# A fused attention and feed-forward kernel: the tile norm as a two-tensor operation, two weight groups split within the attention, VectorE sums in the last pair, and a loop of 24 pairs

## The chip, the cores and the metric

The kernel runs on one core of a Trainium2 chip. The metric is the device time of one execution in microseconds. The kernel before took 3695.54 us (median of three runs, 3692.19 to 3699.18).

## The reference

A pre-norm transformer block on x of shape (8, 1024, 256), all in float32. `ln` is the plain normalisation without gain.

```python
def attn(x):                       # x is ln(x) already; it is normalised once more
    xn = (x - mean) / sqrt(var + 1e-5) * gamma
    q, k, v = xn @ Wq, *split(xn @ Wkv, 2)          # 16 heads of 64
    q, k = rotary(q) * 64 ** -0.5, rotary(k)
    kt = einsum('bhnd,hde->bhne', k, W_bilinear)
    return (softmax(q @ kt.T) @ v) @ Wo
def ffn(x):
    h = gelu(layer_norm(x, ln1) @ ternary(w1).T + b1)     # exact gelu, 1024 wide
    return layer_norm(h, ln2) @ ternary(w2).T + b2
x = x + attn(ln(x)); x = x + ffn(ln(x))
```

`ternary(w)` scales w by the mean of |w|, rounds, clips to -1..1 and scales back.

## The kernel before

Three parts follow each other: `prologue`, `attention`, `feed_forward`.

The attention works on 64 pairs (8 batches of 8 pairs; a pair is two heads). Every engine runs the same order by hand, `span(k, t, b)`, in which pair t is attended while pair t+1's row maxima and pair t+2's projections are made. Pairs -2 and -1 only prepare. `pairs` writes spans -2, -1 and 0 straight, then a hardware loop whose body is eight spans, seven turns (pairs 1 to 56), then pairs 57 to 63 straight. A span has four quarters q. In each, TensorE makes four key tiles' scores for two heads (L641, L645, L649, L653) between maximum scores of the next pair (L692), then in quarters 0 and 1 the projections K and Q (L737), in quarter 2 the values (L754), in quarter 3 the bilinear keys (L778) and the transposed negated maxima (L782), and last attn_out (L812). In quarters 0 and 2 the sums of the probabilities are multiplied with ones (L698). TensorE's queue runs in this order; a wait holds all that stands behind it.

ScalarE makes the exponentials (L456) and the high parts of split numbers. VectorE reduces the maxima (L583), rotates (L571, L573; two halves are swapped by DMA on SP's queue in between), makes low parts (q_lo, L593) and inverts the sums (L513). GpSimd adds the probabilities up, seven sums for each half of a pair (L395, in order; the first adds two tiles of `prob`), finishes the rotations (L401), multiplies z (L406).

Each span with `has_tile` also normalises one tile of 128 rows of the next batch: statistics on VectorE at the end of the span before (L517), the power on GpSimd (L417), the norm itself on VectorE in quarter 2 (L527):

```python
nc.vector.tensor_scalar(xn[:, :], xin[u][:, :], xmv[:, 0:1], xrs[:, 0:1], ALU.subtract, ALU.mult)
```

TensorE transposes it (L761) behind the values and ahead of L698. The parts go to HBM and come back once per batch.

Wq, Wk and Wv come in four groups. The prologue loads all four, splits groups 0 and 1 on ScalarE and VectorE, 2 and 3 on ScalarE and GpSimd (L94, L88) into the memory of `prob`, and stores all in HBM (L75); the attention loads group after group. The attention begins with constants on GpSimd and VectorE (L502 to L507), for which all engines wait. In pair 63 VectorE also makes the ternary weights: row sums (L550) in quarter 0, two times three passes in quarters 1 and 2, the low part of Wo in quarter 3.

Of the kernel before, what the change touches and what calls it, by code (L numbers as in the profile page):

```python
# [6 lines left out]
F = mybir.dt.float32  # L7
# [21 lines left out]
def prologue(nc, x, wqkv, wbil, gamma, cos_in, ident_in, w_scr, XT, W, WB, stage, tables, ident, gam, w_out):  # L29
# [3 lines left out]
    with ExitStack() as ctx:  # L33
        sb = lambda n, s, d: ctx.enter_context(nc.sbuf_tensor(n, s, d))
        sem = lambda n: ctx.enter_context(nc.semaphore(n))
        raw = sb("w_raw", [P, GROUPS, KT, GW], F)
# [9 lines left out]
        x_in, w_in = [sem(f"x0_in{u}") for u in two], [sem(f"w0_in{g}") for g in range(GROUPS)]  # L46
# [3 lines left out]
        w_hi, w_lo, w_lo_pool, wb_made, pow_const = (sem(n) for n in ("w0_hi", "w0_lo", "w0_lo_pool", "wb0_made", "pow0_const"))  # L50
# [4 lines left out]
        parts = [W[0][:, :, :, :], W[1][:, :, :, :], stage[0], stage[1]]  # L55

        @blk.sync
        def _(sp):
            for u in two:
                sp.dma_start(xin[u][:, :, :], xv[u]).then_inc(x_in[u], 16)  # L60
            sp.dma_start(ident[:, :], ident_in).then_inc(small_in, 16)
            sp.dma_start(gam[:, :], gamma).then_inc(small_in, 16)
            for g in two:
                sp.dma_start(raw[:, g, :, :], wv[g]).then_inc(w_in[g], 16)
            sp.wait_ge(cleared, 1)
            for e in two:
                sp.dma_start(braw[e * DH:(e + 1) * DH, :, e * DH:(e + 1) * DH],
                             wbil.rearrange("(g e) d c -> e d g c", e=2)[e]).then_inc(b_in, 16)
            sp.dma_start(tables, cos_in).then_inc(table_in, 16)
            for g in range(2, GROUPS):  # L70
                sp.dma_start(raw[:, g, :, :], wv[g]).then_inc(w_in[g], 16)
            for g in range(GROUPS):
                sp.wait_ge(w_hi, g + 1)
                sp.wait_ge(w_lo if g < 2 else w_lo_pool, g % 2 + 1)
                sp.dma_start(w_scr[g], parts[g].bitcast(F)).then_inc(w_out, 16)  # L75
            sp.wait_ge(table_in, 16)

        @blk.gpsimd
        def _(pool):
# [6 lines left out]
            for g in range(2, GROUPS):  # L86
                pool.wait_ge(w_hi, g + 1)
                nc.gpsimd.tensor_tensor(parts[g][:, 1], raw[:, g, :, :], parts[g][:, 0], ALU.subtract).then_inc(w_lo_pool, 1)  # L88

        @blk.scalar  # L90
        def _(act):
            def weights(g):
                act.wait_ge(w_in[g], 16)
                nc.scalar.activation(parts[g][:, 0], raw[:, g, :, :], ACT.Copy).then_inc(w_hi, 1)  # L94
# [13 lines left out]
            for g in range(2, GROUPS):  # L108
                weights(g)

        @blk.vector
        def _(dve):
# [24 lines left out]
            def weights(g):  # L137
                dve.wait_ge(w_hi, g + 1)
                nc.vector.tensor_tensor(parts[g][:, 1], raw[:, g, :, :], parts[g][:, 0], ALU.subtract).then_inc(w_lo, 1)
# [22 lines left out]
QUADS = 4  # L162
RING = 8
# [19 lines left out]
def attention(nc, x, xt_scr, w_scr, z_scr, w_out, XT, W, V, WB, prob, space, ident, gam, alpha, ffn_in, ffn_parts, next_loads):  # L183
    with ExitStack() as ctx:
# [36 lines left out]
        exped, x_red, added = per_head("probs_made"), per_head("max_reduced"), sem("probs_added")  # L221
# [11 lines left out]
        ffn_sum, ffn_total, ffn_scaled, tern_made, wo_made = (sem(f"ffn_{n}") for n in ("sums", "total", "scaled", "ternary", "wo_split"))  # L233
        w_in, xt_in = [sem(f"w_in2{u}") for u in two], sem("xt_in2")
        blk = ctx.enter_context(nc.Block())
        CONSTS = 8
# [8 lines left out]
        def pairs(eng, span):  # L245

            for t in (-2, -1, 0):
                span(t, t, t // PAIRS)
            loops = (T - 3) // PAIRS
            with eng.Fori(0, loops) as i:  # L250
                for c in range(1, PAIRS + 1):
                    span(c, PAIRS * i + c, i + c // PAIRS)
            for t in range(PAIRS * loops + 1, T):
                span(t, t, t // PAIRS)

        def has_tile(k):
            return k <= T - PAIRS
# [12 lines left out]
        def _(sp):  # L270
# [44 lines left out]
            def span(k, t, b):  # L315
# [20 lines left out]
                if proj:  # L336
# [3 lines left out]
                    if has_tile(k):  # L340
# [23 lines left out]
                if attn:  # L364
                    store_z(t, 0)
            pairs(sp, span)
# [3 lines left out]
            for u in two:  # L370
                wait(sp, x_stored[u], 16 * ((T - PAIRS + 4 - u) // 2))
# [3 lines left out]
        def _(pool):  # L375
# [5 lines left out]
            pool.wait_ge(const, CONSTS)  # L381

            def add(t, n):
                half, j = n // 8, n % 8
                if j == 0:
# [22 lines left out]
            def span(k, t, b):  # L408
                attn, prep, proj = has(k)
                for q in range(QUADS):  # L410
                    for jj in range(4):
                        if attn:
                            add(t, 4 * q + jj)
# [14 lines left out]
        def _(act):  # L428
            for s in exped + hi_made + [v_copied, nm_hi, z_copied, x_hi]:
                act.sem_inc(s, CREDIT)  # L430
            act.wait_ge(const, CONSTS)
# [7 lines left out]
            def span(k, t, b):  # L439
# [4 lines left out]
                for q in range(QUADS):  # L444
# [27 lines left out]
                    if k == T - 1 and q == 1:  # L472
# [25 lines left out]
        def _(dve):  # L498
            for s in x_red + cos_made + sin_made + lo_made + [negm_made, nm_lo, inv_made, x_stats, x_aggr, x_var, x_normed, x_lo]:
                dve.sem_inc(s, CREDIT)  # L500
            for nm in NM:
                nc.vector.memset(nm[:, :].bitcast(F), 0.0).then_inc(const, 1)  # L502
            nc.vector.memset(negm[:, :], 0.0).then_inc(const, 1)
            nc.vector.memset(onesr[:, :].bitcast(F), 0.0).then_inc(zeroed, 1)
            dve.wait_ge(zeroed, 1)
            for e in two:
                nc.vector.memset(onesr[e * DH:e * DH + 2, :].bitcast(F), 1.0).then_inc(const, 1)  # L507
            dve.wait_ge(const, CONSTS)
# [15 lines left out]
            def normalise(t, u):  # L524
                wait(dve, x_rs, t + 3)
                wait(dve, x_turned, t + 2)
                nc.vector.tensor_scalar(xn[:, :], xin[u][:, :], xmv[:, 0:1], xrs[:, 0:1], ALU.subtract, ALU.mult).then_inc(x_normed, 1)  # L527
# [17 lines left out]

            def last_weights(q):
                if q == 0:
                    dve.wait_ge(raw_in, 48)
                    for m in two:
                        nc.vector.tensor_reduce(rowabs[:, m:m + 1], f_raw[m], axis=AX.X, op=ALU.add,  # L550
                                                apply_absolute_value=True).then_inc(ffn_sum, 1)
                if q == 1:
# [5 lines left out]
                if q == 2:  # L558
                    ternary(1)
                if q == 3:  # L560
# [14 lines left out]
            def span(k, t, b):  # L575
                attn, prep, proj = has(k)
                u = k % 2
                for q in range(QUADS):
# [11 lines left out]
                    if q == 1:  # L590
# [4 lines left out]
                        if proj:  # L595
                            rotate(t, Q)
                    if q == 2 and has_tile(k):
                        normalise(t, u)
                        x_low(t, u)
                    if q == 2 and attn:  # L600
                        invert(t, 0)
                    if k == T - 1:
                        last_weights(q)
                    if q == 3:
# [14 lines left out]
                        if has_tile(k):  # L619
# [6 lines left out]
        def _(pe):  # L626
            for s in s_made + x_made + pv_made + proj_made + [v_made, kt_made, nm_turned, l_made, x_turned]:
                pe.sem_inc(s, CREDIT)
            pe.wait_ge(const, CONSTS)

# [64 lines left out]
            def sums(t, h):  # L695
                for e in two:
                    wait(pe, added, 14 * t + 7 * h + 7)
                    nc.tensor.matmul(M[rows(e), :], ones[:, :], psums[h][:, e, :], start=True, stop=True).then_inc(l_made, 1)  # L698

            def span(k, t, b):  # L700
# [5 lines left out]
                order = [(xp, wp, c) for xp, wp in ((0, 0), (1, 0), (0, 1)) for c in range(KT)]  # L706
                for q in range(QUADS):
# [55 lines left out]
                    if k == T - 1 and q == 1:  # L763
# [52 lines left out]
            sums(T - 1, 1)  # L816
# [335 lines left out]
def build(nc, a, out):  # L1152
# [4 lines left out]
    with ExitStack() as ctx:  # L1157
# [24 lines left out]
        with ExitStack() as inner:  # L1182
            WB = sb("wb_blocks", [P, PAIRS, P], F, inner)
            prob = sb("prob", [P, RING, 2, HALF], F, inner)
            held = prob[:, :, :, :].rearrange("p a b c -> p (a b c)").bitcast(R)
            stage = [held[:, u * 2 * KT * GW:(u + 1) * 2 * KT * GW].rearrange("p (a t c) -> p a t c", a=2, t=KT) for u in range(2)]
            prologue(nc, a["x"], a["wqkv"], a["wbil"], a["gamma"], a["tables"], a["ident"], w_scr, XT, W, WB, stage,
                     space[:, 0:2 * N], ident, gam, w_out)
            attention(nc, a["x"], xt_scr, w_scr, z_scr, w_out, XT, W, V, WB, prob, space, ident, gam, alpha,
# [44 lines left out]
```

## Time and profile before

| | us |
|---|---|
| runs, median of 3 | 3695.54 |
| the profiled execution | 3700.11 |
| its span, first to last instruction | 3698.3 |
| TensorE busy | 3555.3 (96%) |
| VectorE busy | 3004.4 (81%) |
| GpSimd busy | 2802.3 (76%) |
| ScalarE busy | 1721.3 (47%) |
| granted TensorE clock, mean | 0.987 |

A row of a timeline has the start in us from the span's beginning, the time taken, engine, line, operation, what is written <- what is read, the shape and the count of equal instructions merged; in brackets is the engine's idle time before it and what released it. "issue" means that nothing in the profile was waited for. DVE is VectorE, ACT ScalarE, POOL GpSimd, PE TensorE, SP the queue that issues DMAs. The attention lies between about 28 and 3143 us, the feed-forward part behind it.

### The profile page before, as it was taken

The numbers are of one execution on the slowest core, as the hardware profiler recorded it, in microseconds if no ns is written. First come the engines' busy times: TensorE is split into PE (matmuls) and PEld (weight loads), VectorE is DVE, ScalarE is ACT, GpSimd is POOL, SyncE is SP. The second block draws the span as 40 slices with busy tenths as digits, with TensorE's granted clock in tenths as the row PEclk, the third lists the DMA queues.
The fourth block names the chain that finished last, engine by engine and source line by source line (L and its number), as shares of the span: only waits on it lengthen the run. The fifth ranks groups of instructions, "written<-read, shape, count | busy, mean of one in ns | idle before, by whom it ended". The sixth has DMA issues, their size and how long they took to land. (4 is left out here: it accounts for less than half of the span.)

```text
span 3698.3 us, 71178 instructions
## 1 busy us (share of the span) xinstructions
PE 3555.3 (96%) x22112; PEld 2317.5 (63%) x22112; DVE 3004.4 (81%) x4391; ACT 1721.3 (47%) x3202; POOL 2802.3 (76%) x1417
## 2 busy tenths in 40 slices
PE   5999999999999999999999999999999997899999
PEld 3665655565566556665665566556656664788888
DVE  5888878887888888888888788878887776799998
ACT  1444444444444444444444444444444443455555
POOL 2888888888898888888888888888888888122222
PEclk7999999999999999999999999999999999899999
DMA  4111211121112111211121112111211002333332
GB/s 178 55 61 64 71 50 61 58 77 59 61 59 79 61 61 59 81 61 62 58 81 61 58 58 78 61 61 56 81 61 57 36 35 65 91 94 96 99 94 72
DMA packets 202446, 256.44 MB, mean 69 GB/s; under 512 B 17872, under 2 KB 143312, under 8 KB 197584
## 3 DMA queue, kind: packets, MB, share of 16 engines
q1 hardware_dynamic: 192848, 243.47, 19.3%
q10 hardware_dynamic: 9216, 8.39, 0.6%
q8 instruction: 177, 2.90, 0.3%
q14 instruction: 205, 1.68, 0.1%
HBM read 119.94 MB, written 61.87 MB: 49 GB/s over the span
## 5 line engine op out<-in xcount | busy, mean ns | idle before, releaser
L395 POOL TENSOR_TENSOR prob_sum<-prob_sum,prob 128x1024 f32<-128x1024 f32 x768 | 1896.6, 2470 | 307.6 <-ACT prob L456 271.2
L456 ACT ACTIVATE prob<-scores 128x512 f32<-128x512 f32 x2048 | 1087.1, 598 | 929.5 <-PE scores L653 907.7
L583 DVE TENSOR_REDUCE row_max<-max_scores 128x1 f32<-128x512 f32 x1536 | 1010.2, 686 | 330.8 <-PE max_scores L692 309.7
L812 PE MATMUL attn_out<-prob,v 128*64 128x512 f32 x4096 | 930.3, 596 | 0.0
L641 PE MATMUL scores<-q_hi,k_hi 64*128 64x512 f32 x2048 | 820.6, 403 | 5.6 <-issue 5.6
L653 PE MATMUL scores<-neg_max,ones_rows 64*128 64x512 f32 x2048 | 794.9, 390 | 6.9 <-issue 6.7
L645 PE MATMUL scores<-q_hi,k_lo 64*128 64x512 f32 x2048 | 795.8, 391 | 0.0
L649 PE MATMUL scores<-q_lo,k_hi 64*128 64x512 f32 x2048 | 794.4, 390 | 0.0
L812 PEld LDWEIGHTS attn_out<-prob,v 128*64 128x64 f32 x4096 | 285.9, 137 | 557.1 <-issue 556.0
L692 PE MATMUL max_scores<-k_hi,q_hi 64*128 64x512 f32 x1536 | 549.6, 411 | 12.0 <-DVE k_lo L617 5.6
L641 PEld LDWEIGHTS scores<-q_hi,k_hi 64*128 64x128 f32 x2048 | 376.0, 184 | 259.1 <-issue 213.8
L513 DVE RECIPROCAL sum_inverted<-shared 128x512 f32<-128x512 f32 x128 | 428.8, 3350 | 39.0 <-PE shared L698 38.8
L653 PEld LDWEIGHTS scores<-neg_max,ones_rows 64*128 64x128 f32 x2048 | 377.3, 185 | 41.5 <-issue 9.3
L649 PEld LDWEIGHTS scores<-q_lo,k_hi 64*128 64x128 f32 x2048 | 377.2, 185 | 32.6
L645 PEld LDWEIGHTS scores<-q_hi,k_lo 64*128 64x128 f32 x2048 | 377.0, 185 | 21.9
L395 POOL TENSOR_TENSOR prob_sum<-prob 128x1024 f32<-128x1024 f32 x128 | 306.9, 2398 | 82.8 <-ACT prob L456 82.2
L946 POOL TENSOR_TENSOR up_scale<-veps_b,halfpow 128x1 f32<-128x1 f32 x64 | 35.1, 549 | 426.5 <-DVE up_biased L1075 402.3
L583 DVE TENSOR_REDUCE row_max<-shared 128x1 f32<-128x512 f32 x512 | 348.3, 680 | 0.3 <-PE shared L692 0.3
L437 ACT ACTIVATE z_stage<-attn_out 128x512 f32<-128x512 f32 x128 | 76.5, 598 | 553.8 <-PE attn_out L812 553.8
L401 POOL TENSOR_TENSOR rows<-rows 128x1024 f32<-128x1024 f32 x128 | 305.0, 2383 | 27.2 <-DMA rows<-rows 21.4
L692 PEld LDWEIGHTS max_scores<-k_hi,q_hi 64*128 64x128 f32 x1536 | 265.4, 185 | 30.5 <-DVE row_max L583 8.3
L737 PE MATMUL shared<-xt_batch,w_group 128*128 128x512 f32 x768 | 216.0, 417 | 19.1 <-DVE ones_rows L507 18.8
(130 smaller groups left out, 5017.4 us busy)
## 6 DMA issues: line engine op xcount, KB each, us to landing
rows<-rows SPq DMA_DIRECT2D x512, 128.0 KB, 2.0
w_group<-w_parts SPq DMA_DIRECT2D x30, 1536.0 KB, 6.9
attn_normalised<-z_stage SPq DMA_DIRECT2D x128, 256.0 KB, 2.0
v<-attn_normalised SPq DMA_DIRECT2D x64, 512.0 KB, 4.1
x_turned_parts<-x_tile_parts SPq DMA_DIRECT2D x52, 256.0 KB, 2.7
xt_batch<-x_turned_parts SPq DMA_DIRECT2D x7, 1792.0 KB, 10.4
x_in<-in_x SPq DMA_DIRECT2D x64, 128.0 KB, 3.7
out_y<-result ACTq DMA_DIRECT2D x64, 128.0 KB, 1.7
```

The costliest lines, as they stand in the source:

```text
L395: nc.gpsimd.tensor_tensor(psums[half][:, :, :], a, prob[:, n % RING, :, :], ALU.add).then_inc(added, 1)
L401: nc.gpsimd.tensor_tensor(rot[x][:, :], rot[x][:, :], swapped[x][:, :], ALU.add).then_inc(rot_made[x], 1)
L456: nc.scalar.activation(prob[:, n % RING, e, :], S[e][n % 2][:, :], ACT.Exp).then_inc(exped[e], 1)
L513: nc.vector.reciprocal(inv[:, :], M[:, :]).then_inc(inv_made, 1)
L583: nc.vector.reduce_max(mx[1 - u][:, e, n // 2, n % 2:n % 2 + 1], bank_of(e, jj)[:, :], axis=AX.X)\
L641: nc.tensor.matmul(out, KH[u][rows(e), keys], QH[u][rows(e), q], start=True, stop=False)
L645: nc.tensor.matmul(out, KL[u][rows(e), keys], QH[u][rows(e), q], start=False, stop=False)
L649: nc.tensor.matmul(out, KH[u][rows(e), keys], QL[u][rows(e), q], start=False, stop=False)
L653: nc.tensor.matmul(out, onesr[rows(e), :], NM[u][rows(e), q], start=False, stop=True).then_inc(s_made[e], 1)
L692: nc.tensor.matmul(bank_of(e, jj)[:, :], QH[v][rows(e), tile * P:(tile + 1) * P], KH[v][rows(e), cols(part)], start=True, stop=True).then_ ...
L737: last = nc.tensor.matmul(out, w[:, wp, kt, base:base + P], XT[:, xp, kt, cols(c)], start=m == 0, stop=m == len(order) - 1)
L812: nc.tensor.matmul(O[rows(e), :], V[k // 2 % 2][:, j, col:col + DH], prob[:, n % RING, e, :], start=j == 0, stop=j == 7).then_inc(pv_made[ ...
```

## The change

1. `BODY` is 24 pairs: two turns (pairs 1 to 48), and pairs 49 to 63 straight.
2. The norm is a `scalar_tensor_tensor` whose second tensor is the power, broadcast along the row.
3. `has_tile` ends with pair 53 instead of 56.
4. The prologue splits groups 0 and 1 alone. Groups 2 and 3 are loaded behind them (into V[1] and the end of `prob`), split at the beginning of the attention on ScalarE and GpSimd, and stored by SP at the end of span -2. VectorE's constants move to quarter 2 of span -2, and the waits for them to span -1.
5. In pair 63 VectorE makes the seven sums of the second half (`add_last`). The row sums move to quarter 3 of pair 62, ahead of the negated maximum; the ternary passes and Wo move to quarters 0 and 1 of pair 63.

```diff
+BODY = 3 * PAIRS
-            loops = (T - 3) // PAIRS
+            loops = (T - 3) // BODY
             with eng.Fori(0, loops) as i:
-                for c in range(1, PAIRS + 1):
-                    span(c, PAIRS * i + c, i + c // PAIRS)
+                for c in range(1, BODY + 1):
+                    span(c, BODY * i + c, i * (BODY // PAIRS) + c // PAIRS)
         def has_tile(k):
-            return k <= T - PAIRS
+            return k < T - PAIRS - 2
...
-                nc.vector.tensor_scalar(xn[:, :], xin[u][:, :], xmv[:, 0:1], xrs[:, 0:1], ALU.subtract, ALU.mult)
+                nc.vector.scalar_tensor_tensor(xn[:, :], xin[u][:, :], xmv[:, 0:1], xrs[:, 0:1].to_broadcast([P, DIM]),
+                                               ALU.subtract, ALU.mult)
...
# prologue, sync
-            for g in range(2, GROUPS):
-                sp.dma_start(raw[:, g, :, :], wv[g]).then_inc(w_in[g], 16)
-            for g in range(GROUPS):
+            for g in two:
+                sp.dma_start(late[g], wv[2 + g]).then_inc(late_in[g], 16)
+            for g in two:
                 sp.wait_ge(w_hi, g + 1)
# attention, scalar and gpsimd, at the beginning
+            for g in two:
+                act.wait_ge(late_in[g], 16)
+                nc.scalar.activation(stage[g][:, 0], late[g], ACT.Copy).then_inc(late_hi, 1)
+            for g in two:
+                pool.wait_ge(late_hi, g + 1)
+                nc.gpsimd.tensor_tensor(stage[g][:, 1], late[g], stage[g][:, 0], ALU.subtract).then_inc(late_lo, 1)
# attention, sync, at the end of a span
+                if k == -2:
+                    for g in two:
+                        sp.wait_ge(late_lo, g + 1)
+                        sp.dma_start(w_scr[2 + g], stage[g].bitcast(F)).then_inc(w_out, 16)
+                    sp.wait_ge(zeroed, 6)
# vector, in span's quarter q
+                    if q == 2 and k == -2:
+                        constants()
                     if q == 2 and has_tile(k):
                         normalise(t, u)
                         x_low(t, u)
                     if q == 2 and attn:
                         invert(t, 0)
+                    if k == T - 2 and q == 3:
+                        row_sums()
                     if k == T - 1:
                         last_weights(q)
+                        for n in range(4 * q, 4 * q + 4):
+                            if n > 8:
+                                add_last(n)
+            def add_last(n):
+                for e in two:
+                    wait(dve, exped[e], 16 * (T - 1) + n + 1)
+                a = prob[:, 0, :, :] if n == 9 else psums[1][:, :, :]
+                ...
+                nc.vector.tensor_tensor(psums[1][:, :, :], a, prob[:, n % RING, :, :], ALU.add).then_inc(added_last, 1)
# tensor
+                if k == -1:
+                    pe.wait_ge(const, 3)
+                    pe.wait_ge(zeroed, 6)
```

## Rows read from the trace of the kernel before

**Rows 1.** Timeline of TensorE: where pairs 1, 9, 19, 20, 57, 58 begin.

```profile
141.29 0.50 PE L641 MATMUL scores<-q_hi,k_hi 64*128 64x512 f32 x1
...
522.07 0.49 PE L641 MATMUL scores<-q_hi,k_hi 64*128 64x512 f32 x1 [1.10 <-issue]
...
1002.54 0.50 PE L641 MATMUL scores<-q_hi,k_hi 64*128 64x512 f32 x1
...
1049.99 0.50 PE L641 MATMUL scores<-q_hi,k_hi 64*128 64x512 f32 x1
...
2817.09 0.50 PE L641 MATMUL scores<-q_hi,k_hi 64*128 64x512 f32 x1
...
2863.37 0.50 PE L641 MATMUL scores<-q_hi,k_hi 64*128 64x512 f32 x1
```

**Rows 2.** Timeline of TensorE, quarter 2 of loop pair 19.

```profile
1032.62 1.60 PE L754 MATMUL max_scores<-w_group,xt_batch 128*128 128x256 f32 x12
1034.76 0.44 PE L761 MATMUL max_scores<-ident,x_tile_normed 128*128 128x128 f32 x2 [0.54 <-DVE x_tile_normed L527]
1035.13 1.08 PE L698 MATMUL shared<-prob_sum,ones 128*64 128x512 f32 x4
```

**Rows 3.** Timeline of TensorE, quarter 2 of straight pair 59, without a tile.

```profile
2939.52 1.60 PE L754 MATMUL max_scores<-w_group,xt_batch 128*128 128x256 f32 x12
2941.05 1.08 PE L698 MATMUL shared<-prob_sum,ones 128*64 128x512 f32 x4
```

**Rows 4.** Timeline of VectorE, pair 19: q_lo and the norm.

```profile
1020.78 2.03 DVE L593 TENSOR_TENSOR q_lo<-rows,q_hi 128x1024 fp32r<-128x1024 f32 x1
...
1032.16 2.55 DVE L527 TENSOR_SCALAR x_tile_normed<-x_tile,x_mv,x_rs 128x256 f32<-128x256 f32 x1
```

**Rows 5.** Timeline of GpSimd beside them.

```profile
1020.43 1.29 POOL L406 TENSOR_TENSOR z_stage<-z_stage,sum_inverted 128x512 f32<-128x512 f32 x1
1021.67 5.82 POOL L395 TENSOR_TENSOR prob_sum<-prob_sum,prob 128x1024 f32<-128x1024 f32 x2
...
1029.81 2.39 POOL L395 TENSOR_TENSOR prob_sum<-prob_sum,prob 128x1024 f32<-128x1024 f32 x1
1032.16 2.39 POOL L395 TENSOR_TENSOR prob_sum<-prob 128x1024 f32<-128x1024 f32 x1
```

**Rows 6.** Two lines over all executions: shortest/median/longest in ns, first and last start.

```profile
L527 DVE TENSOR_SCALAR x_tile_normed<-x_tile,x_mv,x_rs x59: 400/2547/2603, 42.4 to 2799.3; 128x256 f32<-128x256 f32 x59
...
L593 DVE TENSOR_TENSOR q_lo<-rows,q_hi x64: 1211/2027/2883, 67.6 to 3063.6; 128x1024 fp32r<-128x1024 f32 x64
```

**Rows 7.** Timeline of TensorE at the start.

```profile
32.29 2.93 PE L737 MATMUL shared<-xt_batch,w_group 128*128 128x512 f32 x6 [18.77 <-DVE ones_rows L507]
...
37.77 1.65 PE L737 MATMUL shared<-xt_batch,w_group 128*128 128x512 f32 x6 [0.34 <-DVE rows L573]
...
50.76 0.76 PE L692 MATMUL max_scores<-k_hi,q_hi 64*128 64x512 f32 x1 [4.08 <-DVE k_lo L617]
```

**Rows 8.** Timeline of SP's queue, the prologue's last stores.

```profile
23.56 3.69 SPq L75 DMA_DIRECT2D w_parts<-prob  x2
```

**Rows 9.** Timeline of VectorE, the attention's first work.

```profile
35.58 0.43 DVE L517 BATCH_NORM_STATS2 x_stats<-x_tile 128x6 f32<-128x256 f32 x1 [3.34 <-DMA x_tile<-in_x]
```

**Rows 10.** Windows: length, busy time (count) per engine, granted clock, DMA share, GB/s.

```profile
21.00:32.00 11.00, 0.00 (x0) 0.00 (x0) 2.27 (x5) 0.84 (x1) 6.18 (x5) 0.50 1.01 430
```

**Rows 11.** Timeline of TensorE at the end of the attention.

```profile
3083.02 0.33 PE L782 MATMUL max_scores<-ident,neg_max_cols 128*128 128x128 f32 x1 [1.43 <-DVE neg_max_cols L609]
...
3112.07 1.79 PE L698 MATMUL shared<-prob_sum,ones 128*64 128x512 f32 x4 [3.38 <-POOL prob_sum L395]
...
3135.59 1.98 PE L698 MATMUL shared<-prob_sum,ones 128*64 128x512 f32 x4 [9.26 <-POOL prob_sum L395]
```

**Rows 12.** Timeline of VectorE in pair 63: row sums, an inverse.

```profile
3095.77 4.42 DVE L550 TENSOR_REDUCE ffn_row_rowabs<-rows 128x1 f32<-128x2048 f32 x2
...
3113.90 3.36 DVE L513 RECIPROCAL sum_inverted<-shared 128x512 f32<-128x512 f32 x1 [4.17 <-PE shared L698]
```

More of the change, by code:

```diff
@@ L26, with prologue @@
 ROUND = 1.5 * 2.0 ** 23
-def prologue(nc, x, wqkv, wbil, gamma, cos_in, ident_in, w_scr, XT, W, WB, stage, tables, ident, gam, w_out):
+def prologue(nc, x, wqkv, wbil, gamma, cos_in, ident_in, w_scr, XT, W, WB, late, late_in, tables, ident, gam, w_out):
     STEPS, ST = 2, 4
@@ L45, in prologue @@
         bank = [[ctx.enter_context(nc.psum_tensor(f"xt_bank{u}{k}", [P, ST * P], F)) for k in range(KT)] for u in two]
-        x_in, w_in = [sem(f"x0_in{u}") for u in two], [sem(f"w0_in{g}") for g in range(GROUPS)]
+        x_in, w_in = [sem(f"x0_in{u}") for u in two], [sem(f"w0_in{g}") for g in two]
         b_in, small_in, table_in, cleared = sem("b0_in"), sem("small0_in"), sem("tables0_in"), sem("wb0_cleared")
@@ L500, in _, with constants @@
                 dve.sem_inc(s, CREDIT)
[L501 to L508, printed above, removed]
+            def constants():
+                for nm in NM:
+                    nc.vector.memset(nm[:, :].bitcast(F), 0.0).then_inc(zeroed, 1)
+                nc.vector.memset(negm[:, :], 0.0).then_inc(zeroed, 1)
+                nc.vector.memset(onesr[:, :].bitcast(F), 0.0).then_inc(zeroed, 1)
+                dve.wait_ge(zeroed, 4)
+                for e in two:
+                    nc.vector.memset(onesr[e * DH:e * DH + 2, :].bitcast(F), 1.0).then_inc(zeroed, 1)
             def invert(t, h):
@@ L544, in ternary, with row_sums @@
                 nc.vector.tensor_scalar(f_tern[m], w, -ROUND, None, ALU.add).then_inc(tern_made, 1)
+            def add_last(n):
+                for e in two:
+                    wait(dve, exped[e], 16 * (T - 1) + n + 1)
+                a = prob[:, 0, :, :] if n == 9 else psums[1][:, :, :]
+                if n == 9:
+                    wait(dve, l_made, 4 * (T - 2) + 4)
+                else:
+                    dve.wait_ge(added_last, n - 9)
+                nc.vector.tensor_tensor(psums[1][:, :, :], a, prob[:, n % RING, :, :], ALU.add).then_inc(added_last, 1)
+            def row_sums():
+                dve.wait_ge(raw_in, 48)
+                for m in two:
+                    nc.vector.tensor_reduce(rowabs[:, m:m + 1], f_raw[m], axis=AX.X, op=ALU.add,
+                                            apply_absolute_value=True).then_inc(ffn_sum, 1)
             def last_weights(q):
                 if q == 0:
[L548 to L552, printed above, removed]
                     dve.wait_ge(ffn_total, 1)
@@ L693, in max_score, with sums @@
                                  start=True, stop=True).then_inc(x_made[e], 1)
-            def sums(t, h):
+            def sums(t, h, last=False):
                 for e in two:
-                    wait(pe, added, 14 * t + 7 * h + 7)
+                    if last and h:
+                        pe.wait_ge(added_last, 7)
+                    else:
+                        wait(pe, added, 14 * t + 7 * h + 7)
                     nc.tensor.matmul(M[rows(e), :], ones[:, :], psums[h][:, e, :], start=True, stop=True).then_inc(l_made, 1)
@@ L815, in _ @@
             wait(pe, inv_made, 2 * (T - 1) + 1)
-            sums(T - 1, 1)
+            sums(T - 1, 1, True)
 def feed_forward(nc, x, z_scr, kept, alpha, g1, b1, g2, b2, bias2, ident_in, out):
```

63 lines of the change are left out of this document (29 added, 34 removed).

## The prediction

> **What bounds the kernel now.** I read the timeline of TensorE first, because its queue runs in order and is never empty: one pair of heads begins with L641, and from one such start to the next the loop needs 47.45 us (1002.54 to 1049.99), the pairs that stand behind the loop without a tile to normalise 46.28 [rows 1]. The reader should look for what breaks this rhythm. First, the loop's jump back: from pair 1 to pair 57 are 2675.80 us, where 56 pairs of 47.45 would be 2657.20, so six jumps cost 18.60, 3.10 each; the row at 522.07 shows the engine idle for "issue", nothing that another engine owes it [rows 1]. Second, one stall in every pair with a tile: the transpose L761 waits for VectorE's x_tile_normed [rows 2].
>
> Then the timelines of VectorE and GpSimd over the same stretch, to see why that norm is late. It starts at 1032.16 and ends 2.55 us later, though the shortest of the 59 took 0.40 [rows 4, 6]. A GpSimd sum ends at 1032.20, the next runs 1032.16 to 1034.55, and the norm ends 0.16 behind that one [rows 4, 5]: it is held for the whole of a GpSimd instruction, and the median of 2.55 says that the other pairs go alike [rows 6].
>
> **1. The loop of 24 pairs.** It takes 48 pairs in two turns, one jump instead of six. Saved: 18.60 - 3.10 = 15.5. If a jump's price grew with the body (three times as long), the one would cost 9.3 and 9.3 would be saved; at best it costs no more than the idle of the row, 1.10, and 17.5 are saved [rows 1]. The trace has only bodies of eight pairs; I take 15.5, as the stall stands at the jump itself and the pairs between show none.
>
> The Trainium skill (Runtime: NRT & Kernel Launch, Instruction fetch mechanics) says that prefetch is sequential and that a taken branch to a target outside the window must fetch its page first. By it the price belongs to the jump and not to the length, which gives 15.5 rather than 9.3; the trace agrees as far as the idle at 522.07 goes [rows 1].
>
> Pairs 49 to 56 become straight code. A loop pair is 1.17 longer than a straight one without a tile. Of this the tile has 0.98 (L754 for max_scores to L698: 2.51 against 1.53 [rows 2, 3]); 0.2 is left for the loop's form. Five straight pairs with a tile save 0.2 each, 1.0. Pairs 54 to 56 lose their tile, which was for a batch that nobody reads, and save 1.17 each, 3.5. Together 4.5 (3.5 to 5).
>
> **2. The norm with two tensor operands.** It is done in 53 pairs (1 to 53) beside GpSimd's sums. What the stall is worth: of the 0.98, the two transposes need 0.37 [rows 2], so 0.61 is stall. Unheld, the norm would end before 1033, more than a microsecond ahead of L761, and TensorE would not wait: 53 x 0.61 = 32.3. But is it unheld? No row shows a scalar_tensor_tensor with two SBUF tiles beside a GpSimd sum. The nearest is q_lo (L593), a subtraction of two SBUF tiles: it starts at 1020.78 inside GpSimd's z_stage product, which ends at 1021.72, and ends at 1022.81; alone it took 1.21, here 2.03 [rows 4 to 6]. So it waited 0.94 and ran 1.09, and the GpSimd sum behind it grew (two in 5.82 against 2.39 for one [rows 5]). Two tensor operands are held just like the present form. I take that.
>
> When is the lock free? q_lo had waited long before its GpSimd instruction ended, and came next. The norm comes 0.04 us before the end of one sum, when the next has already started, and loses [rows 4, 5]. Both phases hang on TensorE's order in the quarters before the stall, which the change leaves as they are; so the new form should also lose to the sum that ends at 1034.55. Behind its release q_lo needed 1.09 for 1024 elements, so 256 need about 0.28 (an estimate from that row: a quarter of 1.07, and 0.02 that does not shrink), where the present form needs 0.16. The norm then ends 0.13 later, and TensorE with it: 53 x 0.13 = -7. Bounds: -7 and +32.3. I take -7.
>
> The Trainium skill (SBUF — State Buffer, Who interferes with whom) says that a VectorE instruction with two SBUF inputs contends with a GpSimd one that reads SBUF, and that the second to come waits until the first is done. By it this term is -7; if the rule did not cover this form, +32.3. The trace agrees for the subtraction, with 0.94 of waiting [rows 4, 5].
>
> **3. Two weight groups later.** Now the prologue ends with the store of the fourth group, issued by 27.25 [rows 8]; afterwards with the second group's. VectorE's zeros, which release the first matmul at 32.29 [rows 7], go to quarter 2 of pair -2, beside its waits for transfers. TensorE could start as soon as the prologue ends; but VectorE's first work, L517, waits for x_tile until 35.58 [rows 9], behind the stores in the DMA queue. Two stores of 1.57 MB at 430 GB/s [rows 10] are 7.3, and these move behind pair -2's transfers: rotations start 7.3 earlier. Then TensorE idles between the K and the Q projection, and its clock, which fell to 1.2 GHz while it idled before 32.29 (0.50 granted [rows 10]), may be low again: six of the projection's matmuls took 2.93 at the slow rate and 1.65 at the fast [rows 7], so twelve lose up to 2.6. The high and low parts of the late groups on ScalarE and GpSimd lie beside waits; their stores go out when the queue is empty, before pair -1's swaps. The first L692 of 50.76 [rows 7] comes 5 earlier (0 to 8). I take 5.
>
> **4. The last pair.** Now the last sums wait 9.26 for GpSimd, after 3.38 in the middle [rows 11]. VectorE takes seven of GpSimd's 14 adds; the nearest row is q_lo, as many elements, with 1.21 alone [rows 6], and GpSimd is done with its sums by then. The same seven held by GpSimd would be 2.03 each, 5 more. Against this, the row sums (4.42 [rows 12]) move ahead of the negated maximum in the pair before, and L782, which already waits 1.43 for that [rows 11], waits 4.4 more, with L812 queued behind it and pair 63 behind that. GpSimd's first sum of pair 63 then comes some 4 later, and one or two more of its sums meet a ternary pass, at about 1 each as in the sum behind q_lo [rows 5]: the first half's sums leave at 3118 instead of 3112 [rows 11]. VectorE follows with the inverse (3.36 [rows 12], from about 3121, when its ternary steps are done) and seven adds of 1.3 to 1.4, so the last L698 starts at 3134, against 3135.59 [rows 11]. Gain 1 (-4 to +5).
>
> **The sum.** 15.5 + 4.5 - 7 + 5 + 1 = 19. The profiled execution took 3700.1 (span 3698.3); 3681 there. The median of the runs is 3695.5, 4.6 less; from it 19 gives 3677. The rest, the feed-forward part, is untouched.
>
> **Rivals.**
> A. The norm is not held, or comes early enough to win the lock. For it: the norm comes only 0.04 us before the release that it misses [rows 4, 5]. Against it: q_lo, and that the present norm loses in nearly all pairs (median 2.55 [rows 6]). Then +32.3 instead of -7: 3695.5 - 58.3 = 3637.
> B. Slower: the new norm, once it has lost, loses to one more GpSimd sum (2.39 [rows 5]) before L761. Everything else saves 26, over 53 pairs 0.49 us each; a norm later than that by more turns the sign. With 2.39 + 0.13 in each pair: 3695.5 - 26 + 134 = 3803. Against it: both forms took the next release in every row seen.
> C. The change does too little: the jump costs 9.3, the start gains nothing and the tail loses 4: 9.3 + 4.5 - 7 - 4 = 3, 3693. For it: each of the three has its low bound there; against it: they are independent.
>
> **How the numbers follow.** Forecast 0.66, A 0.25, C 0.05, B 0.04. The forecast's own range is 3668 to 3688 (start and tail ±9 together). A measurement here tells 0.2% (7.4 us) from no change. To leave out no more than 2 in 10 the range must reach into A: 3632 to 3689. Faster: forecast and A, 0.91 less 0.01 at the edge, 0.90; same: C and that edge, 0.06; slower 0.04.
>
> **What would show it.** Right: one idle "issue" at L641 within the attention instead of six; L527's successor at 2.6 us or more, with L761's idle at about 0.67 against 0.54; the first L692 at about 46; L782 of pair 62 waiting near 6 us; the last L698 released by VectorE. Wrong: a norm of about 0.5 us and no idle at L761 (A); one near 5 us (B); the one jump well above 4.4 us.

## The result and the profile after

The changed kernel took 3681.72 us (median of seven runs, 3679.97 to 3685.34), the kernel before 3698.62 in seven runs beside it (3692.19 to 3699.67): ratio 0.9961, interval 0.9951 to 0.9970. It is faster by 0.39%, which is 14.4 us; the two medians lie 16.9 apart. The prediction was 3677, 19 faster, with a range of 3632 to 3689. The profiled spans are 3698.3 and 3679.1, 19.2 apart, so the trace can be laid beside the sum term by term.

In the changed kernel, called after from here on, before's L641 is L662, L692 is L713, L698 is L722, L754 is L781, L761 is L788, L782 is L809, L737 is L764; the norm L527 is L532.

TensorE's timeline, where pairs 0, 1, 20, 21, 25, 26, 49, 50, 57, 58, 62 and 63 begin, and one row inside pair 25:

```profile
85.55 0.50 PE L662 MATMUL scores<-q_hi,k_hi 64*128 64x512 f32 x1
135.09 0.50 PE L662 MATMUL scores<-q_hi,k_hi 64*128 64x512 f32 x1
...
1039.75 0.50 PE L662 MATMUL scores<-q_hi,k_hi 64*128 64x512 f32 x1
...
1087.34 0.50 PE L662 MATMUL scores<-q_hi,k_hi 64*128 64x512 f32 x1
...
1278.14 0.49 PE L662 MATMUL scores<-q_hi,k_hi 64*128 64x512 f32 x1 [0.21 <-issue]
...
1281.38 0.39 PE L662 MATMUL scores<-q_hi,k_hi 64*128 64x512 f32 x1 [1.51 <-issue]
...
1327.78 0.50 PE L662 MATMUL scores<-q_hi,k_hi 64*128 64x512 f32 x1
...
2422.88 0.50 PE L662 MATMUL scores<-q_hi,k_hi 64*128 64x512 f32 x1
...
2470.18 0.50 PE L662 MATMUL scores<-q_hi,k_hi 64*128 64x512 f32 x1
...
2798.19 0.50 PE L662 MATMUL scores<-q_hi,k_hi 64*128 64x512 f32 x1
...
2844.51 0.50 PE L662 MATMUL scores<-q_hi,k_hi 64*128 64x512 f32 x1
...
3029.66 0.50 PE L662 MATMUL scores<-q_hi,k_hi 64*128 64x512 f32 x1
...
3073.89 0.51 PE L662 MATMUL scores<-q_hi,k_hi 64*128 64x512 f32 x2
```

Against [rows 1], pair 1 starts 6.20 earlier and pair 57 18.90 earlier (2817.09 - 2798.19). So the start brought 6.2 and the stretch from pair 1 to pair 57 brought 12.7. Within it only one jump is left (1.51 of "issue" at 1281.38), and a loop pair is 47.59 long (1087.34 - 1039.75), 0.14 more than before's 47.45: every pair pays back a part of what was gained at the jumps. A straight pair with a tile takes 47.30 (49), one without 46.32 (57).

TensorE in quarter 2 of pair 20, against [rows 2]:

```profile
1069.83 1.60 PE L781 MATMUL max_scores<-w_group,xt_batch 128*128 128x256 f32 x12
1072.12 0.44 PE L788 MATMUL max_scores<-ident,x_tile_normed 128*128 128x128 f32 x2 [0.69 <-DVE x_tile_normed L532]
1072.49 1.08 PE L722 MATMUL shared<-prob_sum,ones 128*64 128x512 f32 x4
```

The norm on VectorE there, GpSimd beside it, and the norm over all executions (shortest, median, longest in ns), against [rows 4 to 6]:

```profile
1069.37 2.70 DVE L532 SCALAR_TENSOR_TENSOR x_tile_normed<-x_tile,x_mv,x_rs 128x256 f32<-128x256 f32 x1
```
```profile
1067.05 2.39 POOL L398 TENSOR_TENSOR prob_sum<-prob_sum,prob 128x1024 f32<-128x1024 f32 x1
1069.40 2.39 POOL L398 TENSOR_TENSOR prob_sum<-prob 128x1024 f32<-128x1024 f32 x1
```
```profile
L532 DVE SCALAR_TENSOR_TENSOR x_tile_normed<-x_tile,x_mv,x_rs x56: 472/2677/2721, 38.3 to 2641.5; 128x256 f32<-128x256 f32 x56
```

The norm arrives 0.07 before one GpSimd sum ends (1069.44), loses to the next, and ends 0.28 behind that one (1072.07 against 1071.79). Before, the ends lay 0.16 apart.

TensorE at the start, against [rows 7]:

```profile
21.86 2.90 PE L764 MATMUL shared<-xt_batch,w_group 128*128 128x512 f32 x6 [7.96 <-issue]
...
29.47 2.00 PE L764 MATMUL shared<-xt_batch,w_group 128*128 128x512 f32 x6 [2.17 <-DVE rows L589]
...
40.92 0.69 PE L788 MATMUL max_scores<-ident,x_tile_normed 128*128 128x128 f32 x2 [3.75 <-DVE x_tile_normed L532]
...
46.20 0.46 PE L713 MATMUL max_scores<-k_hi,q_hi 64*128 64x512 f32 x1 [1.50 <-DVE k_lo L640]
```

The first matmul is 10.4 earlier, the first L713 only 4.6. In between stands a wait of 3.75 for the norm of the first tile. Before, there was none; that norm on VectorE and TensorE behind it were:

```profile
42.42 2.05 DVE L527 TENSOR_SCALAR x_tile_normed<-x_tile,x_mv,x_rs 128x256 f32<-128x256 f32 x1
```
```profile
44.53 0.44 PE L761 MATMUL max_scores<-ident,x_tile_normed 128*128 128x128 f32 x2
```

VectorE's constants and that norm in after, and GpSimd beside it:

```profile
35.53 0.91 DVE L508 MEMSET neg_max<- 128x1024 f32 x1 [0.16 <-issue]
...
38.32 2.54 DVE L532 SCALAR_TENSOR_TENSOR x_tile_normed<-x_tile,x_mv,x_rs 128x256 f32<-128x256 f32 x1
```
```profile
38.24 2.34 POOL L404 TENSOR_TENSOR rows<-rows 128x1024 f32<-128x1024 f32 x1 [2.23 <-DMA rows<-rows]
```

TensorE in the last two pairs, against [rows 11], and VectorE's sums:

```profile
3068.41 0.47 PE L809 MATMUL max_scores<-ident,neg_max_cols 128*128 128x128 f32 x1 [5.60 <-DVE neg_max_cols L632]
...
3100.38 1.98 PE L722 MATMUL shared<-prob_sum,ones 128*64 128x512 f32 x4 [4.67 <-POOL prob_sum L398]
3117.15 1.08 PE L722 MATMUL shared<-prob_sum,ones 128*64 128x512 f32 x4 [1.45 <-DVE prob_sum L560]
```
```profile
3106.82 1.16 DVE L560 TENSOR_TENSOR prob_sum<-prob 128x1024 f32<-128x1024 f32 x1
3108.12 8.88 DVE L560 TENSOR_TENSOR prob_sum<-prob_sum,prob 128x1024 f32<-128x1024 f32 x6
```

Pairs 62 and 63 of before begin here:

```profile
3048.47 0.50 PE L641 MATMUL scores<-q_hi,k_hi 64*128 64x512 f32 x1
...
3086.86 0.51 PE L641 MATMUL scores<-q_hi,k_hi 64*128 64x512 f32 x2
```

Pair 62 is 44.23 long (3073.89 - 3029.66), against 38.39 before; the wait of 9.26 for GpSimd is down to 1.45, now for VectorE. The last sums start 18.44 earlier than before's, so the tail lost 0.46 of the 18.90. The feed-forward stage, untouched, gave the last 0.8.

### The profile page after: what moved, and what is told of

Its sections match the earlier page's. It is cut to its first block and busy times, and to the rows that moved or that the text cites. A ratio compares the mean times of both kernels' runs of the same rounds, so it can differ in the third digit from the quotient of the medians.

```text
span 3679.1 us, 69836 instructions
## 1 busy us (share of the span) xinstructions
PE 3552.7 (97%) x22106; PEld 2307.7 (63%) x22106; DVE 3004.0 (82%) x4377; ACT 1719.3 (47%) x3196; POOL 2786.8 (76%) x1407
## 5 line engine op out<-in xcount | busy, mean ns | idle before, releaser
L662 PE MATMUL scores<-q_hi,k_hi 64*128 64x512 f32 x2048 | 823.0, 404 | 1.7 <-issue 1.7
L713 PE MATMUL max_scores<-k_hi,q_hi 64*128 64x512 f32 x1536 | 548.4, 410 | 9.3 <-DVE k_lo L640 3.0
L662 PEld LDWEIGHTS scores<-q_hi,k_hi 64*128 64x128 f32 x2048 | 375.5, 184 | 255.4 <-issue 207.8
L973 POOL TENSOR_TENSOR up_scale<-veps_b,halfpow 128x1 f32<-128x1 f32 x64 | 35.2, 551 | 426.7 <-DVE up_biased L1102 402.8
L713 PEld LDWEIGHTS max_scores<-k_hi,q_hi 64*128 64x128 f32 x1536 | 265.1, 185 | 29.0 <-DVE row_max L599 7.6
L764 PE MATMUL shared<-xt_batch,w_group 128*128 128x512 f32 x768 | 216.5, 418 | 10.1 <-issue 8.0
## 6 DMA issues: line engine op xcount, KB each, us to landing
xt_batch<-x_turned_parts SPq DMA_DIRECT2D x7, 1792.0 KB, 10.4
```

Source lines behind the costliest of these rows:

```text
L662: nc.tensor.matmul(out, KH[u][rows(e), keys], QH[u][rows(e), q], start=True, stop=False)
L713: nc.tensor.matmul(bank_of(e, jj)[:, :], QH[v][rows(e), tile * P:(tile + 1) * P], KH[v][rows(e), cols(part)], start=True, stop=True).then_ ...
L764: last = nc.tensor.matmul(out, w[:, wp, kt, base:base + P], XT[:, xp, kt, cols(c)], start=m == 0, stop=m == len(order) - 1)
```

## Experiments

All ratios are to the kernel before, run beside them (medians 3697.17, 3696.98 and 3697.28 in the three groups). Differences to after are to its median of 3681.72. The medians of before in the three groups, and the 3698.62 beside after, lie up to 1.6 apart, so a difference to after of less than about 2 says nothing.

**The old norm in the new kernel.**

```diff
-                nc.vector.scalar_tensor_tensor(xn[:, :], xin[u][:, :], xmv[:, 0:1], xrs[:, 0:1].to_broadcast([P, DIM]),
-                                               ALU.subtract, ALU.mult).then_inc(x_normed, 1)
+                nc.vector.tensor_scalar(xn[:, :], xin[u][:, :], xmv[:, 0:1], xrs[:, 0:1], ALU.subtract, ALU.mult).then_inc(x_normed, 1)
```

> The changed kernel with the norm as it was, one tensor and two column scalars; all else as changed. Theory: both forms are held until the GpSimd sum beside them ends, and the new one then needs 0.13 us more; so the pair falls from 47.60 to 47.45 us, the idle time before the transpose from 0.68 to 0.54, and the whole is 53 x 0.13 = 7 us faster than the changed kernel (about 3675). Rival: the pair is 0.15 longer because the loop's body has 24 pairs; then the pair stays at 47.60 and the time at 3682.

3675.45 us, ratio 0.9943 (0.9929 to 0.9956): 6.3 faster than after (8.1 by the spans; 6.9 of it between pairs 1 and 57, the rest at the start). Its loop pairs are 47.47 long, so the 0.14 belong to the norm and not to the longer body. The two-operand form costs what the prediction charged it with.

**The norm on GpSimd, right behind its power.** It also waits there for the transposes of the tile before.

```diff
# gpsimd, behind the power
+                            wait(pool, x_rs, t + 3)
+                            ...
+                            wait(pool, x_turned, t + 2)
+                            ...
+                            nc.gpsimd.tensor_scalar(xn[:, :], xin[k % 2][:, :], xmv[:, 0:1], xrs[:, 0:1], ALU.subtract, ALU.mult)...
# vector, quarter 2
-                        normalise(t, u)
```

> The changed kernel with the norm on GpSimd, right behind its power, in GpSimd's own order, so that no VectorE instruction waits for its port. Theory: the whole idle time before the transpose is the wait for that port; it goes, some 0.75 us in each of 53 pairs, 40 us in all (about 3642), GpSimd's sums come about 0.7 later and still in time for the matmul with ones, which they now precede by about 2 us. Rival: GpSimd becomes late by that 0.7 and more; then the idle time stands before the matmul with ones and the time stays near 3680.

3633.26 us, ratio 0.9829 (0.9816 to 0.9843): 48.5 faster than after. TensorE in quarter 2 of pair 20, and the norm on GpSimd:

```profile
1050.33 1.60 PE L780 MATMUL max_scores<-w_group,xt_batch 128*128 128x256 f32 x12
1051.77 0.38 PE L787 MATMUL max_scores<-ident,x_tile_normed 128*128 128x128 f32 x2
1052.08 1.08 PE L721 MATMUL shared<-prob_sum,ones 128*64 128x512 f32 x4
```
```profile
1038.53 2.26 POOL L425 TENSOR_SCALAR x_tile_normed<-x_tile,x_mv,x_rs 128x256 f32<-128x256 f32 x1 [0.31 <-POOL x_rs L420]
```

The bracket behind the transposes is gone: they find the tile done 11 us earlier. The norm takes 2.26 on GpSimd, about as long as it was held on VectorE, but nothing waits for it there. A loop pair is 46.68 long, 0.92 less than after's, more than the 0.69 of the idle row; where the other 0.2 come from I did not trace.

**Body of eight pairs.** The loop body of before, with six turns instead of seven, so that pairs 49 to 63 stay straight; the rest as after.

```diff
-BODY = 3 * PAIRS
+BODY = PAIRS
-            loops = (T - 3) // BODY
+            loops = 6
```

> The changed kernel with a loop body of 8 pairs in six turns over the same pairs 1 to 48: five jumps back instead of one, and nothing else. Theory: a jump has its own price, 2.3 to 3.1 us, whatever lies between; 4 more cost 9 to 12 us (about 3692). Rival: the price grows with the body; then a jump over 8 pairs costs a third of the 2.3 of the one over 24, five cost 4 us, and the time rises by 1.5.

3694.31 us, ratio 0.9991 (0.9982 to 1.0000): 12.6 slower than after, for four more jumps. TensorE at the second of the five:

```profile
900.39 0.49 PE L662 MATMUL scores<-q_hi,k_hi 64*128 64x512 f32 x1 [0.77 <-issue]
...
903.69 0.40 PE L662 MATMUL scores<-q_hi,k_hi 64*128 64x512 f32 x1 [1.57 <-issue]
```

Measured over the two pairs that each touches, the five jumps lengthen the rhythm by 2.6, 2.9, 4.7, 2.8 and 4.2; after's one by 2.3, with a body three times as long. The price is the jump's and does not grow with the body. It is paid twice, at the pair's begin and some 3 us on. In after's jump seven packets of 8 KB on queue q14, which brings instructions, lie between 1278 and 1283 us, where the 30 us from 1000 on have one: the jump goes with fetching code.

**No loop over the pairs.**

```diff
-            loops = (T - 3) // BODY
-            with eng.Fori(0, loops) as i:
-                ...
-            for t in range(BODY * loops + 1, T):
+            for t in range(1, T):
```

> The changed kernel without a loop, all 64 pairs straight. Theory: the one jump (2.3 us) goes, and 48 pairs get the length of the straight ones with a tile, 47.29 instead of 47.60; together 17 us (about 3665). Rival: the 0.31 belongs to the last batch's pairs and not to straight code; then only the jump goes, 2 us. Second rival: fetching three times as much straight code holds the engines; then it is slower than 3682.

3705.11 us, ratio 1.0021 (1.0012 to 1.0030): 23 slower than after, where 17 faster was expected. The trace parts it at the last matmuls of the sums. They start at 3097.00, 20.2 earlier than after's. Of this 3.1 lie ahead of pair 1 and 17.0 between pairs 1 and 57: the attention did gain the 17 (its pairs with a tile are 47.31 long instead of 47.60, and the jump is gone), so it was not held by its straight code, as the second rival would have it. From the last sums to the end, called the stage below, this kernel takes 602.1 and after 562.0. The feed-forward part is the same code, a loop of its own with six jumps back. VectorE behind the first, and TensorE:

```profile
3222.42 0.15 DVE L1046 TENSOR_SCALAR veps_c<-gelu_square_sum 128x1 f32<-128x1 f32 x1 [3.33 <-issue]
...
3224.92 0.69 DVE L1050 TENSOR_TENSOR g_turned_lo<-turn_c,g_turned_hi 128x512 fp32r<-128x512 f32 x1 [1.58 <-issue]
```
```profile
3230.33 0.69 PE L1150 MATMUL turn_b<-ident,x_gained 128*128 128x128 f32 x2 [5.11 <-DVE x_gained L1088]
```

Over the six turns VectorE waits 20.0 and 8.9 at these two lines, for nothing that another engine owes it; after has no such wait. These are 28.9 of the 40.1; the rest I have not placed. The queue q14 from 3174 to 3654 us, in this kernel and then in after (packets, MB, share of the DMA engines):

```profile
q14 instruction: 34, 0.28, 0.2%
```
```profile
q14 instruction: 7, 0.06, 0.0%
```

So in the straight kernel code was fetched again at the jumps back (8 KB at a time: 0.28 MB by 34), which in after is kept. How much code is one such block? From 150 to 3000 us of the straight attention 97 fetches stand beside 12543 instructions of VectorE, ScalarE, GpSimd and SyncE, 129 for each, so I count 128 to a block. One turn is 265 VectorE instructions. In the straight attention 31 of those fetches come where VectorE's running count is 56 to 68 beyond a multiple of 128, for 28 blocks of its own. The loop body begins at 57 there; with the boundaries taken to be at 60 to 64 it reaches over three of them, into four blocks. In after it begins at 71 and touches three. That became the theory, and two runs tested it from both sides.

**The straight kernel, shifted by 48 instructions.**

```diff
+            for _ in range(48):
+                dve.sem_inc(carrier, 1)      # VectorE, at the beginning of the attention
```

> The straight attention (no loop over pairs, the time was 3705), with 48 semaphore increments added on VectorE at the beginning of the attention, where it waits 8 us for its first tile. In the straight kernel the attention ended 20 us earlier than after's, but each of the six jumps back of the loop in the MLP stage cost about 6.7 us more, with VectorE's first two instructions behind the jump late by 3.3 and 1.5 us and four fetches of 8 KB on the instruction queue there; after shows none. Theory (where VectorE's loop body of 265 instructions lies decides it: in the straight kernel it begins just ahead of a block boundary of 128 instructions and touches four blocks, elsewhere three): shifted by 48, the jumps cost nothing, the MLP stage is 40 us shorter, and the time is 3705 - 40 = about 3664. Rival (a long straight program, or its size in memory, makes the loop behind it slow, or the loop is slow for another reason than place): the time stays at 3705.

3669.87 us, ratio 0.9928 (0.9914 to 0.9941): 35.2 faster than unshifted. The stage takes 563.4 again, 39 less. Pair 0 starts at 88.0 instead of 82.4, which the expectation had set at nothing. The increments (their number, the shortest, median and longest in ns, the first and last start in us), and VectorE's first work behind them:

```profile
L503 DVEq EVENT_SEMAPHORE  x48: 21/21/21, 21.1 to 25.9; - x48
```
```profile
28.40 0.43 DVE L520 BATCH_NORM_STATS2 x_stats<-x_tile 128x6 f32<-128x256 f32 x1 [9.71 <-DMA x_tile<-in_x]
```

The increments end 2.5 ahead of that work, which waits for its tile, so they are covered. The tile landed 8.2 after its issue, in the unshifted kernel 6.8, which puts that work 1.3 later (28.40 against 27.07), and TensorE's granted clock from 32 to 36 us was 0.50 instead of 1.00; why, this run doesn't tell.

**After, shifted by 114 instructions.** The same lines with 114.

> After with 114 semaphore increments on VectorE at the beginning of the attention, and nothing else changed: they put VectorE's loop body of the MLP stage to the same place against the block boundaries of 128 instructions that it has in the straight kernel. Theory of the place: six jumps of the MLP stage cost 6.7 us more each, the time rises by 40 us to about 3722, and VectorE shows idle times of 3.3 and 1.5 us that nothing on the trace ends, six times. Rival (the loop was slow because of the straight attention ahead of it): the time stays at 3681 to 3684.

3727.76 us, ratio 1.0084 (1.0071 to 1.0098): 46 slower than after. Some six of those lie at the start (pair 0 begins at 91.7), where the filling is not covered: the tile landed 6.8 after its issue here too.

```profile
L507 DVEq EVENT_SEMAPHORE  x114: 21/21/21, 21.0 to 32.0; - x114
```
```profile
32.07 0.43 DVE L524 BATCH_NORM_STATS2 x_stats<-x_tile 128x6 f32<-128x256 f32 x1 [13.39 <-issue]
```

The stage takes 602.8. VectorE behind the first jump:

```profile
3248.37 0.15 DVE L1052 TENSOR_SCALAR veps_c<-gelu_square_sum 128x1 f32<-128x1 f32 x1 [3.19 <-issue]
3250.51 1.29 DVE L1056 TENSOR_TENSOR g_turned_lo<-turn_c,g_turned_hi 128x512 fp32r<-128x512 f32 x2 [1.99 <-issue]
```

The stall came to a kernel that had none and left the kernel that had it. The filling itself is not the cause, as the shifted straight kernel has it and no stall. In all thirteen kernels of this document the body begins, by the same count, at 7, 33, 71, 72, 105 or 119 where the stage takes 559 to 563 us, and at 57 in the two where it takes 602 and 603. That the place decides is shown by this; that it does so by the number of blocks rests on the fetches counted above.

**The old start in the new kernel.** Both late groups split ahead of the attention and constants at its beginning, as in before.

> The start of before (both weight groups split ahead of the attention, constants at its beginning), the rest as after. Theory (the early start is one of the terms and is kept whole): pair 0 starts about 6 us later than after's 85.6, near 91.7, and the time is about 6 us above after's 3681.7, near 3688. Rival (the early start is given back, because the second half of the start still waits for tables or for the weights' scratch): pair 0 later, but the time within 2 us of after's.

3684.51 us, ratio 0.9968 (0.9957 to 0.9980): 2.8 slower than after. Pair 0 starts at 89.6, 4.0 later, and the last sums 3.0 later. Between theory (6) and rival (within 2). The same start gave 91.7 in before's execution, and the new one lies between 82.1 and 86.2 in the profiles that have it unchanged or with another norm, so one execution tells the start to about 2 us only. In the five that have it with VectorE's norm and without filling, pair 0 begins at 84.7 in the mean, against 89.6 and 91.7 with the old start: some 6 by the profiles, 2.8 by the time of this run.

**Row sums behind the negated maxima in pair 62.**

```diff
-                    if k == T - 2 and q == 3:
-                        row_sums()                 # ahead of the negated maxima
+                        if k == T - 2:
+                            row_sums()             # behind them
```

> The only edit: in pair 62 the row sums on VectorE (4.4 us) stand behind the negated maxima instead of ahead of them. Theory (the row sums hold TensorE by the 5.6 us idle time ahead of the transposition of the negated maxima): that idle time falls to about 1.2 us, pair 63 starts about 4.4 us earlier, the time falls by about 4 us to 3677 or 3678. Rival (pair 63 is bound by GpSimd's sums of the exponentials, whose end doesn't move): pair 63 starts earlier, the wait ahead of its last matmuls of the sums grows by as much, and the time stays within 1 us of after's 3681.7.

3674.22 us, ratio 0.9940 (0.9926 to 0.9954): 7.5 faster than after. TensorE:

```profile
3064.14 0.33 PE L809 MATMUL max_scores<-ident,neg_max_cols 128*128 128x128 f32 x1 [1.42 <-DVE neg_max_cols L630]
...
3094.95 1.98 PE L722 MATMUL shared<-prob_sum,ones 128*64 128x512 f32 x4 [5.13 <-POOL prob_sum L398]
3111.73 1.31 PE L722 MATMUL shared<-prob_sum,ones 128*64 128x512 f32 x4 [2.33 <-DVE prob_sum L560]
```

The wait of 5.60 is 1.42 again, pair 62 is 38.4 long, and the last sums come 5.4 earlier than after's. The other 2.9 of the profile lie in the feed-forward stage (559.1 against 562.0), where the granted clock over the first 57 us behind the last sums was 0.79 in the mean against 0.76. They do not belong to the edit: the two kernels at the end of this section have it too, and take 561.5 and 561.8 there.

**The old tail in the new kernel.** Row sums, ternary passes and adds as in before, 14 increments of filling, which keep the place of the feed-forward loop's body.

> The last two pairs as in before (row sums, the last weights' sums and the last pair's adds in before's order, with GpSimd taking the adds that after gives to VectorE), the rest as after; 14 semaphore increments on VectorE at the beginning of the attention keep its loop body of the MLP stage at after's place. Theory (the tail part is worth next to nothing: pair 62 is 5.9 us longer in after than in before, and the last pair gets 5.5 back): the time stays within 1.5 us of after's 3681.7, with pair 62 at 38.4 and not 44.2, and the wait ahead of the last matmuls of the sums at about 9 us. Rival (the row sums' place is a pure loss and VectorE's adds gain nothing): 4 to 6 us faster than after. Rival (the adds on VectorE are a gain of their own): 4 to 6 us slower.

3681.91 us, ratio 0.9956 (0.9943 to 0.9970): 0.2 from after. Pair 62 is 38.4 long, and the last sums wait 8.36 for GpSimd and start at 3117.70, after's at 3117.15. With the run above, the tail part is a gain of 5 to 6 by VectorE's adds and a loss of as much by the row sums' place.

**Two edits together, and three.** The norm on GpSimd and the row sums behind, with the loop; then without it.

> Two edits to after: the tile norm on GpSimd right behind its power, and the row sums of pair 62 behind the negated maxima; the loop of 24 pairs stays. Theory (they add up): 3633 less 5 to 7, about 3627. Rival (in the last pair GpSimd's sums, not the row sums, are what ends last once the norm is on GpSimd): 3632 to 3634, no gain over the norm alone.

> Three edits to after at once: the tile norm on GpSimd right behind its power, no loop over pairs, the row sums of pair 62 behind the negated maxima. VectorE's loop body of the MLP stage then begins 10 instructions behind a block boundary and touches three blocks, so it needs no filling. Theory (the parts add up): 3633 for the norm on GpSimd, less about 3 for the jump, less 48 x 0.2 for the shorter straight pairs, less 6 for the row sums: about 3615. Rival (they share one cover, the wait ahead of the last sums and TensorE itself): 3625 or more. Rival (the place is not what decides the loop of the MLP stage): 3655 or more.

3626.82 us, ratio 0.9811 (0.9797 to 0.9824), and 3614.66 us, ratio 0.9776 (0.9762 to 0.9789). Both come out as the sum of the single edits. The second is 67 faster than after; its straight pairs with a tile are 46.53 long, and its last sums start at 3052.59.

## Why the prediction came out as it did

**The loop (15.5 and 4.5).** Confirmed in size, though the reason that was given, a stall at the jump itself, covers only a part: the rows show it in two places. From pair 1 to pair 49 after's 48 pairs took 2287.79; 48 of 47.60 would be 2284.8, so the jump and some small blips cost 3.0, and 18.6 - 3.0 = 15.6 were saved. The rival of a price that grows with the body has fallen: 2.3 with 24 pairs, 2.6 to 4.7 with eight. The straight pairs with a tile gained more than the 0.2 that I left for the loop's form: 47.45 to 47.17 with the old norm, 0.28; with the pairs that lost their tile, 4.9 in all instead of 4.5.

The Trainium skill (Runtime: NRT & Kernel Launch, Instruction fetch mechanics) has a taken branch stall where its target lies outside the window of pages that the engine holds. The trace agrees in kind, and more sharply than the prediction used it: the same six jumps in the feed-forward stage cost nothing or 40 us, as VectorE's 265 instructions touch three blocks or four. The size of a block is the one measured here, 8 KB, and not the page's. Its remark that kernels prefer full unrolling holds for the attention here (17 us), and for this whole kernel only after 48 instructions of filling.

**The norm (-7).** Confirmed: -6.3 by the runs with the old form, -6.9 by the trace between pairs 1 and 57, 0.14 a pair by the rows. The order of arrival was right too: the norm comes 0.07 before the end of a sum and takes the next release. Rival A would have been 3637. What TensorE's wait for the norm is worth was shown by taking the norm away from VectorE: 3633. There the norm also comes 11 us earlier, so that run does not part the hold from the lateness; the hold rests on the rows, where the norm is 2.70 long and ends 0.28 behind the GpSimd sum. The rule of the Trainium skill that was weighed there (SBUF — State Buffer, Who interferes with whom), a second SBUF input as a claim on what GpSimd reads through, agrees with these rows, 2.68 in the middle against 0.47 for the shortest.

**The start (5).** The sum's own mark, the first L692 (L713 in after), came 4.6 earlier, pair 1 6.2; undone alone the start is worth 2.8 by the time and 4.0 to 6 by the profiles. That is right in sign and near in size, but by partly wrong steps. VectorE's first work moved by 8.3 (35.58 to 27.28), for the 7.3 of the two stores. The step that failed is the cover for VectorE's constants, which I put "beside its waits for transfers": they run from 35.53 until directly ahead of the first norm, while GpSimd stands idle for 2.23. The norm starts at 38.32, 0.08 behind a GpSimd rotation, is held by it (2.54), and TensorE waits 3.75, so that of the 8.3 only 3.6 are left at the transposes (44.53 to 40.92). With the norm on GpSimd they start at 37.30 without a wait. The low clock took its part: the first six matmuls of the Q projection took 2.00 and the next six 2.77, against 1.65 for six at the fast rate [rows 7]. That 4.6 came out all the same is luck: the wait ahead of the first L713 fell from 4.08 to 1.50, which no step had counted.

**The last pair (+1).** It was about 0: -0.46 by the profile, 0.2 by the run. The two halves are as worked out (L809's wait 5.60 for "4.4 more" than 1.43; the last sums released by VectorE), only slightly mis-sized: against the shift of 18.90 the first half's sums left 7.2 later (3100.38, before 3112.07), for 6 in the working, and the seven adds took 10.0, for 9.1 to 9.8. What I missed is that the loss was not the price of the gain: the row sums behind the negated maxima keep the adds' gain and give 5.4 back.

**The sum.** 6.2 + 12.7 - 0.5 + 0.8 = 19.2 in the profile for a forecast of 19; the median gained 16.9, 2 less, within what medians of the kernel before differ between groups (3695.5 to 3698.6). That the sum met to 0.2 is in part luck: the start gave 1.2 more and the feed-forward stage 0.8 that no term held, the last pair 1.5 less and the stretch between 0.3 less. The time of 3677 was 5 low, and 3.1 of that is the base, 3695.54 for before instead of the 3698.62 beside after.

## What to carry to other kernels

Price a loop by its jumps and by what each of them fetches again, not by the length of its body: here some 3 us for each jump of the attention, and nothing or 6.7 for each of the feed-forward stage. Look for idle "issue" behind the jump on every engine, and for packets on the instruction queue. An edit anywhere ahead of a loop moves its code; when an untouched stage changes its time, compare these rows before explaining it by the edit. Neither of the two forms of the norm on VectorE escaped the hold by GpSimd; what helped was to move it to where it is early, on the engine that held it.

## What had not been expected of the hardware

- Six jumps of an untouched loop cost 40 us more when VectorE's loop body of 265 instructions was placed so that it touched four blocks by the count above instead of three (602.1 and 602.8 us for the stage against 562.0 and 563.4).
- A GpSimd norm of 2.26 us, longer than the 0.47 of VectorE's shortest, made the kernel 48 us faster, since nothing waited for it there.
- Semaphore increments on VectorE took about 0.1 us each (114 from 21.0 to 32.0 us): 48 of them ended ahead of the first tile, and 114 put VectorE's first work off to 32.07, against 27.28.
